# Gated cross-attention and an int8-style feed-forward: reordered openings of the halves, and gate weights held in PSUM

### Which function is being tuned?

```python
def layernorm(x): m = mean(x); v = var(x); return (x - m) / sqrt(v + 1e-5)
def attention(q, ctx):              # q (4, 512, 1024), ctx (4, 64, 1024), float32
    queries = rope(q @ Wq.T)        # 32 heads of 128
    keys, values = rope(ctx @ Wk.T), ctx @ Wv.T      # 8 heads, each used by 4 query heads
    attn = softmax(causal(queries @ keys.T / sqrt(128)))
    return (attn @ values) @ Wd.T
def quant(x, inv):                  # per row
    xs = x * inv; s = max(max(abs(xs)) / 127, 1e-8); return clip(round(xs / s), -127, 127), s
def ffn(x):                         # x as bfloat16
    qg, sg = quant(x, inv_gate); qu, su = quant(x, inv_up)
    gate = qg @ w_gate.T * sg * s_wgate; up = qu @ w_up.T * su * s_wup       # 512 wide
    inter = clip(silu(gate) * up, -10, 10) as bfloat16
    qi, si = quant(inter, inv_inter)
    return qi @ w_down.T * si * s_wdown
x = x + tanh(g_xattn) * attention(layernorm(x), ctx)
x = x + tanh(g_ffn) * ffn(layernorm(x))
```

### Which lines change?

The loads of token tiles 4 to 7 move ahead of two key stores, and the start's instruction lists of ScalarE, GpSimd and VectorE are reordered (the splits of the first query weights stand together, after the last key block's; the square roots stand before the first splits of Wd). Of the last four token turns of a half, three come one query chunk later and the last one chunk earlier. In a half's first group the first three value blocks stand in the third unit and the other three in the fourth behind its score, and ScalarE splits the next query weights after copying three value blocks. In the feed-forward part, the gate rows' weights are copied once into PSUM (896 of 1024 columns), VectorE multiplies those columns and GpSimd the last 128 (tiles 2 to 15); tanh(g_ffn) is multiplied once into the down weights' scales on ScalarE instead of once per tile on VectorE. `GCOLS` is `DIM - P`, 896.

```diff
--- before.py
+++ after.py
@@ -309,6 +311,7 @@
             return red_bank if unit % UNITS < UNITS - 2 else red
 
+        gate_scales = bank(2, 2)[:, P:DIM]
         small_scales = bank(2)[:, 0:16].rearrange("p (k n) -> p k n", k=2)
 
@@ -387,14 +390,14 @@
             load_kv(7, whole, kv_in[7])
             load_wq(0)
-            store_kv(4)
             load_x(4)
             load_x(5)
+            store_kv(4)
+            load_x(6)
+            load_x(7)
             sp.dma_start(gates[:, 0:1], g_att.partition_broadcast(P)).then_inc(gate_in, 16)
             sp.dma_start(gates[:, 1:2], g_ffn.partition_broadcast(P)).then_inc(gate_in, 16)
             store_kv(5)
-            load_x(6)
-            load_x(7)
             sp.dma_start(rope[:, :, KEYS:SEQ], rope_in[:, :, KEYS:SEQ]).then_inc(cst_in, 16)
             sp.dma_start(cst[:, C_MASK:C_ALL], consts[:, C_MASK:C_ALL]).then_inc(cst_in, 16)
@@ -657,25 +660,24 @@
                         values(gg - 1, 6)
                     queries(unit, 2)
-                    if not filled:
-                        turn_rows(half, 4)
                     queries(unit, 3)
                     if filled:
...
                         values(gg - 1, 7)
                     else:
-                        turn_rows(half, 5)
+                        turn_rows(half, 4)
                     queries(unit, 4)
                     if not filled:
+                        turn_rows(half, 5)
+                    queries(unit, 5)
+                    if filled:
+                        outputs(gg - 1, 0)
+                    else:
                         turn_rows(half, 6)
-                    queries(unit, 5)
-                    if filled:
-                        outputs(gg - 1, 0)
+                        turn_rows(half, 7)
                     queries(unit, 6)
                     if filled:
                         outputs(gg - 1, 1)
-                    else:
-                        turn_rows(half, 7)
                     queries(unit, 7)
                 if kind == 1:
@@ -713,22 +715,29 @@
                     if filled:
                         outputs(gg - 1, 12)
+                    else:
+                        values(gg, 0)
                     queries(unit, 5)
-                    values(gg, 0)
+                    values(gg, 0 if filled else 1)
                     queries(unit, 6)
-                    values(gg, 1)
+                    values(gg, 1 if filled else 2)
                     queries(unit, 7)
-                if kind == 3:
-                    if filled:
-                        outputs(gg - 1, 13)
+                if kind == 3 and not filled:
+                    for part in range(1, 4):
+                        queries(unit, part)
+                    score(unit - 1)
+                    for i in range(3):
+                        queries(unit, 4 + i)
+                        values(gg, 3 + i)
+                    queries(unit, 7)
+                if kind == 3 and filled:
+                    outputs(gg - 1, 13)
                     values(gg, 2)
                     queries(unit, 1)
-                    if filled:
-                        outputs(gg - 1, 14)
+                    outputs(gg - 1, 14)
                     values(gg, 3)
                     queries(unit, 2)
-                    if filled:
-                        outputs(gg - 1, 15)
+                    outputs(gg - 1, 15)
                     queries(unit, 3)
                     score(unit - 1)
@@ -995,10 +1004,26 @@
                     exponential(unit - 1)
                     copy_values(gg, 0)
-                    next_wq(unit, 0)
+                    if filled:
+                        next_wq(unit, 0)
                     copy_values(gg, 1)
+                    if not filled:
+                        copy_values(gg, 2)
+                        next_wq(unit, 0)
                     next_wq(unit, 1)
-                if kind == 3:
+                if kind == 3 and not filled:
+                    split_wd(VPG * gg + 3)
+                    split_wd(VPG * gg + 4)
+                    copy_probs(unit - 2)
+                    next_wq(unit, 2)
+                    exponential(unit - 1)
+                    copy_values(gg, 3)
+                    split_wd(VPG * gg + 5)
+                    copy_values(gg, 4)
+                    next_wq(unit, 3)
+                    split_wd(VPG * gg + 6)
+                    copy_values(gg, 5)
+                if kind == 3 and filled:
                     split_wd(VPG * gg + 3)
                     copy_values(gg, 2)
@@ -1066,6 +1093,10 @@
                     act.wait_ge(it_done, n - 1)
                 act.activation(sl[:, n % 2, :], go[:, n % 2, :], ACT.Silu).then_inc(sl_done, 1)
+
+            def down_columns():
+                act.wait_ge(fv_in, 32)
+                act.activation(v_sd[:, :], v_sd[:, :], ACT.Copy, scale=gates[:, 1:2]).then_inc(vd_done, 1)
 
             def last_outputs(half):
@@ -1134,18 +1165,16 @@
             split_kv(6, 1)
             copy_rows(0, 0)
-            split_wq(0, 0)
-            split_wq(0, 1)
             copy_rows(0, 1)
             split_kv(7, 0)
             split_kv(7, 1)
-            split_wq(0, 2)
-            split_wq(0, 3)
+            for k in range(4):
+                split_wq(0, k)
             copy_rows(0, 2)
             copy_rows(0, 3)
+            root(HTILES, slice(BT, HTILES))
             for v in range(WDS):
                 split_wd(v)
-            root(HTILES, slice(BT, HTILES))
             act.wait_ge(gate_in, 32)
             act.activation(gates[:, :], gates[:, :], ACT.Tanh).then_inc(gate_done, 1)
@@ -1167,6 +1196,8 @@
                 if there(s - 1):
                     silu(s - 1)
+                if s == 2:
+                    down_columns()
                 if s < 4:
                     deviations(1, 2 * s)
@@ -1233,8 +1264,11 @@
                         pool.dma_start(wu[:, :, :].rearrange("p c n -> p (c n)"), wu_t).then_inc(fw_in[1], 16)
                 if kind == 3:
-                    split_wd(VPG * gg + 3)
+                    if filled:
+                        split_wd(VPG * gg + 3)
                     add_turned(unit - 1)
+                    if not filled:
+                        split_wd(VPG * gg + 3)
                     split_wd(VPG * gg + 4)
                     next_wq(unit, 2)
@@ -1245,18 +1279,16 @@
             lower_kv(6)
             add_keys(4)
-            split_wq(0, 0)
-            split_wq(0, 1)
+            lower_kv(7)
             add_keys(5)
-            lower_kv(7)
-            split_wq(0, 2)
-            split_wq(0, 3)
+            for k in range(4):
+                split_wq(0, k)
             add_keys(6)
-            for v in range(WDS):
-                split_wd(v)
             add_keys(7)
             pool.wait_ge(kv_store[0], 16 * KVB // 2)
             pool.memset(kblk[:, :, :, :], 0.0).then_inc(k_set, 1)
+            for v in range(WDS):
+                split_wd(v)
             for half in range(HALVES):
                 for u in range(UNITS):
@@ -1272,6 +1304,11 @@
                     pool.wait_ge(tu_ps, n - 1)
                 pool.tensor_tensor(xu[:, n % 2, :], yb[:, n % 2, :], v_iu[:, :], ALU.mult).then_inc(xu_done, 1)
+
+            def scale_last(n):
+                pool.wait_ge(y_done, n + 1)
+                pool.wait_ge(tg_ps, n - 1)
+                pool.tensor_tensor(xg[:, n % 2, GCOLS:], yb[:, n % 2, GCOLS:], v_ig[:, GCOLS:], ALU.mult).then_inc(xp_done, 1)
 
             def gated(n):
@@ -1305,7 +1342,7 @@
                     add_rows(s - 4)
                 if there(s + 1):
-                    pool.wait_ge(xg_done, s + 2)
+                    scale_last(s + 1)
                     scale_up(s + 1)
 
@@ -1546,19 +1583,30 @@
                     if filled:
                         add(gg - 1, 12)
+                    else:
+                        lower_probs(unit - 2)
                     lower_values(gg, 0)
                     lower_values(gg, 1)
+                    if filled:
+                        lower_probs(unit - 2)
+                    else:
+                        lower_values(gg, 2)
+                if kind == 3 and not filled:
+                    turn_second(unit - 1)
+                    softmax_a(unit - 1)
                     lower_probs(unit - 2)
-                if kind == 3:
+                    turn_first(unit)
+                    lower_values(gg, 3)
+                    softmax_b(unit - 1)
+                    lower_values(gg, 4)
+                    lower_values(gg, 5)
+                if kind == 3 and filled:
                     turn_second(unit - 1)
-                    if filled:
-                        add(gg - 1, 13)
+                    add(gg - 1, 13)
                     lower_values(gg, 2)
-                    if filled:
-                        add(gg - 1, 14)
+                    add(gg - 1, 14)
                     lower_values(gg, 3)
-                    if filled:
```

(43 more changed lines are left out.)

### Where does the old version spend its time?

The page is one execution under the profiler, slowest core; times in us unless marked ns, Lnnn a source line. Parts: engine busy times, 40 slices in busy tenths (PEclk is TensorE's granted clock), DMA queues, the critical chain, the costliest instruction groups (busy, mean ns, idle before and its releaser), DMA issues.

```text
span 1502.0 us, 19112 instructions
## 1 busy us (share of the span) xinstructions
PE 1431.9 (95%) x7235; PEld 1169.7 (78%) x7248; DVE 1021.5 (68%) x1578; ACT 562.9 (37%) x863; POOL 611.3 (41%) x415
## 2 busy tenths in 40 slices
PE   7899999999999999998999999999999999987886
PEld 7778888888888888886878888888888888874443
DVE  5967575757576767667465757575666666677997
ACT  4424141414142423244542424232323223248985
POOL 3535252434343443430343434334344334334674
PEclk9999999999999999999999999999999999998999
DMA  8834343433425242438255242423333333473655
GB/s 298 244 79 116 75 112 73 108 84 87 105 70 122 61 115 73 105 80 264 65 145 141 74 104 62 102 71 91 80 93 78 93 85 93 100 223 127 127 116 96
DMA packets 327131, 166.52 MB, mean 111 GB/s; under 512 B 275200, under 2 KB 290048, under 8 KB 326656
## 3 DMA queue, kind: packets, MB, share of 16 engines
q1 hardware_dynamic: 324448, 154.29, 38.8%
q0 software_dynamic: 2592, 11.01, 4.5%
HBM read 132.74 MB, written 35.65 MB: 112 GB/s over the span
## 4 chain that ended last, share of the span: by engine, by line
PE 75%; DVE 13%; DMA 3%; ACT 2%; issue 2%; POOL 2%; SPq 2%; POOLq 0%; ACTq 0%; DVEq 0%
PE psum L558 15%; PE psum L560 15%; PE psum L559 15%; PE psum L612 7%; PE psum L647 7%; PE psum L648 7%; PE psum L649 7%; DVE psum L1577 2%; DVE vw_lo L1317 1%; DVE xg L1583 1%; DVE res L1621 1%; DMA wv_raw<-in_wv_t 1%; SPq L358 1%; POOL rot L1208 1%; DMA wd_raw<-in_wd_t 1%
## 5 line engine op out<-in xcount | busy, mean ns | idle before, releaser
L558 PE MATMUL psum<-xt_hi,wq_hi 128*128 128x512 f32 x1024 | 402.3, 393 | 2.0 <-DVE xt_lo L1317 2.0
L560 PE MATMUL psum<-xt_hi,wq_lo 128*128 128x512 f32 x1024 | 399.4, 390 | 0.0
L559 PE MATMUL psum<-xt_lo,wq_hi 128*128 128x512 f32 x1024 | 399.2, 390 | 0.0
L1180 POOL TENSOR_TENSOR wq_lo<-wq_raw,wq_hi 128x512 fp32r<-128x512 f32 x128 | 170.8, 1345 | 495.0 <-ACT wq_hi L909 495.0
L1478 DVE TENSOR_TENSOR acc<-psum,acc 128x512 f32<-128x512 f32 x224 | 151.5, 681 | 138.2 <-PE psum L649 138.2
L1208 POOL TENSOR_TENSOR rot<-rot 128x1024 f32<-128x1024 f32 x64 | 153.5, 2398 | 214.0 <-DVE rot L1421 213.2
L558 PEld LDWEIGHTS psum<-xt_hi,wq_hi 128*128 128x128 f32 x1024 | 192.9, 188 | 42.3 <-DVE xt_lo L1317 2.8
L560 PEld LDWEIGHTS psum<-xt_hi,wq_lo 128*128 128x128 f32 x1024 | 192.6, 188 | 40.5
L955 ACT ACTIVATE vw_hi<-psum 64x512 fp32r<-64x512 f32 x256 | 151.4, 591 | 193.6 <-PE psum L560 190.0
L559 PEld LDWEIGHTS psum<-xt_lo,wq_hi 128*128 128x128 f32 x1024 | 192.9, 188 | 39.3
L1317 DVE TENSOR_TENSOR vw_lo<-psum,vw_hi 64x512 fp32r<-64x512 f32 x256 | 175.8, 687 | 54.2 <-ACT vw_hi L955 48.0
(11 more groups left out here) (148 smaller groups left out, 1920.4 us busy)
## 6 DMA issues: line engine op xcount, KB each, us to landing
wq_raw<-in_wq_t SPq DMA_DIRECT2D x128, 256.0 KB, 4.3
wd_raw<-in_wd_t SPq DMA_DIRECT2D x128, 256.0 KB, 3.7
p_scratch<-prob SPq DMA_DIRECT2D x60, 256.0 KB, 2.0
pt_raw<-p_scratch SPq DMA_DIRECT2D x240, 64.0 KB, 2.5
acc<-in_x SPq DMA_DIRECT2D x16, 512.0 KB, 4.9
out_x<-acc SPq DMA_DIRECT2D x16, 512.0 KB, 4.1
xa<-out_x SPq DMA_DIRECT2D x16, 512.0 KB, 3.8
out_x<-res POOLq DMA_DIRECT2D x15, 512.0 KB, 5.5
```

Source lines behind the costliest of these rows:

```text
L558: pe.matmul(dst, a_hi, b_hi, start=start, stop=False)
L559: pe.matmul(dst, a_hi, b_lo, start=False, stop=False)
L560: return pe.matmul(dst, a_lo, b_hi, start=False, stop=stop)
L1180: pool.tensor_tensor(dst, full, hi.bitcast(F32), ALU.subtract).then_inc(done, 1)
```

### How fast was the old version?

| What | Before |
| --- | --- |
| Time, median of 3 | 1502.36 us (1499.65 to 1502.42) |
| Time of the profiled execution | 1503.76 us |
| Its span | 1502.0 us, TensorE's mean granted clock 0.993 |
| Busy: TensorE, VectorE, GpSimd, ScalarE | 95%, 68%, 41%, 37% |
| TensorE busy, 25 to 100 us | 65.7 of 75 us |
| TensorE busy, 700 to 800 us | 95.3 of 100 us, granted clock 0.93 in its second half |
| TensorE busy, 200 to 400 us | 200 of 200 us |
| Stretch 1425 to 1450 us (feed-forward): busy VectorE, ScalarE, TensorE, GpSimd | 24.6, 21.9, 20.2, 18.4 of 25 us |
| From one token tile's first row maximum to the next tile's, feed-forward | 8.02 us |
| ScalarE idle ahead of rounding the gate rows, 9 tiles of 1402 to 1475 us | 3.3 us |

### Faster or slower?

Faster: a run takes 1.0% less time than it did.

The changed kernel takes 1486.17 us (median of 4 runs, 1485.64 to 1490.73), the kernel before 1502.39 us (4 runs). The ratio is 0.9896, 95% interval 0.9882 to 0.9910: 16.2 us less. One execution of the kernel before, timed beside the first four experiments, was in a slow state (1624.67 us at a granted clock of 0.848) and is left out of every figure.

What follows compares the result with a forecast made beforehand. TensorE was taken to bound attention and VectorE the feed-forward token tiles. Second half's opening 5.5, start 4 and feed-forward net 4.5 (6.5 less 2) sum to 14 us off 1502.4: 1488.5 us, range 1482 to 1496.

Steps and rivals of the forecast that it cites:

- Opening of the second half of the tokens: Second half's opening: moving value blocks and ScalarE's copies removes most of 3.4 us wait and 2.8 us slow matmuls: 5.5 us.
- The way in which the forecast saw the kernel end slower: Last three value blocks and last token turns each open a new wait in both halves, feed-forward pace unchanged: about 1510 us.
- Start and turns: Start: earlier loads and roots and later turns hide most of 2.4 and 2.3 us waits, later query-weight splits help: 4 us.
- Feed-forward, in a tile: VectorE's scaling of 896 columns out of PSUM takes 1.1 us, 0.76 less; counted 0.65 us for ten tiles, 6.5 us.
- Feed-forward, ahead of the nine tiles that VectorE bounds: ScalarE's scaling of the down weights and VectorE's copy into PSUM, where ScalarE is the limit, cost 2 us.

Runs made afterwards that it cites:

- the first four experiments: Changed kernel with value blocks put back 1485.35 us, or third value block later 1487.65; kernel before with only start and turns 1493.03, or only feed-forward part 1496.18.

### Why was the prediction right, and where it was not?

The time, 1486.2 us, lies in the range, near the forecast 1488.5. The main cause of the 16.2 us: reordering the start and the token turns (the transposes of the late token tiles) alone took the kernel from 1502.6 to 1493.0 us (9.5), and the feed-forward part alone to 1496.2 us (6.4); the moved value blocks (the group's values times a block of Wd) brought nothing. That the sum of 14 us came out near is luck in part: one term was too large by some 5.5 us and two too small, by 5.5 and 1.9.

- Opening of the second half of the tokens: 5.5 us were forecast from moving the value blocks. This step failed. It looked at the half where TensorE waited 3.4 us for a value weight and not at the other half, which runs the same lists and had no such wait. With the blocks put back the changed kernel took 1485.35 us against 1486.17: the move gains only 2.6 us in the second half and costs 3.3 in the first. In both halves the third value block now comes while VectorE is still on the softmax of the unit before (a unit is a pair of query heads), and TensorE waits 2.1 us for its PSUM bank. Delaying that block by two query chunks only moved the wait to the next score (2.9 us, 1487.65 us in all). The way in which the forecast saw the kernel end slower had such a new wait in both halves; it named the last three blocks, and it was the third.
- Start and turns: 4 us were forecast, from the waits of 2.4 and 2.3 us at the token turns. Run alone, this part took 9.5 us off, 7.7 of them ahead of the first score. The term was too small by more than half: it counted little for the 3.0 us of waits at the last key blocks (1.7, 0.8, 0.5), and missed that VectorE's work before the turns was itself slowed by GpSimd. Two products of 128x4 took 0.94 and 1.18 us beside GpSimd's weight splits and 0.16 and 0.22 once those came later; what this is worth by itself was not run. With only the splits, key rows and low parts reordered that serve the last key blocks the kernel took 1501.3 us against 1502.4, which is within the noise: the turns came 1.4 us earlier, and slow matmuls behind them took that back. The turns in the second half gave 1 us, where TensorE's wait of 1.0 us for the last turned tile is gone.
- Feed-forward, in a tile: that the scaling gets faster with one operand in PSUM held, and so did its size, forecast at 1.1 us and measured at 1.09. Why it took 1.86 us before, the forecast did not say: it stood behind a GpSimd instruction, as the last section shows. A tile takes 7.26 us in place of 8.02; 0.65 us were forecast, 0.76 measured, and nine tiles give 6.8 us. Most of it is the operand's place: with the weights read from SBUF again and all else changed the tile takes 7.87 us and the kernel 1492.68 us.
- Feed-forward, ahead of the nine tiles that VectorE bounds: 2 us were to be given back by ScalarE's scaling of the down weights and VectorE's copy. This step failed. The stretch from the first tile's row maximum to the seventh's takes 55.2 us before, 54.8 with the feed-forward part alone and 56.0 in the changed kernel: 0.8 us at most, and 54.7 to 55.4 in the three kernels without the feed-forward part.
- What stays open: the first score came at 84.1 to 84.9 us in four traces with the new start and at 86.6 in the changed kernel's own, where token rows landed at 57.5 us against 56.4 with the start and turns alone; how often that happens was not measured. Of the start part's 9.5 us some 1 us is not located: the long stretch of the second half, which it does not touch, differs by as much between traces (542.6 to 544.4 us).

### What carries over to other kernels?

Where one list serves several passes, price a move in every pass, also in those that had no wait to lose. Waits ahead of the same mark can stand in series, so that one taken away reappears at the next; take the gain of a part from the mark behind the last of them. And where VectorE is the limit beside a busy GpSimd, look at which of its instructions read two SBUF operands: one of them put into PSUM was worth 0.61 of the 0.76 us saved in a tile here, more than fewer elements were, and GpSimd's work put elsewhere in time shortened them as well.

### What did the runs show of the hardware that was not expected?

VectorE's instructions with two SBUF operands wait for GpSimd's instruction in progress, in every size looked at here (128x4, 128x896, 128x1024). The normalising pass with one such operand is slowed too (2.34 us beside GpSimd, 0.81 alone). In the kernel before, a subtraction of 1024 columns on two SBUF operands takes 1.23 us when it starts while GpSimd is idle and 2.35 us when it starts right behind a GpSimd sum (that ran from 56.30 to 57.59 us). The gate rows' scaling does the same: 1.23 us in the first token tile, where GpSimd is idle, and 1.86 us in the tile at 1421 us. The timelines of VectorE and GpSimd show it:

```profile
44.13 1.23 DVE L1317 TENSOR_TENSOR wk_lo<-wk_raw,wk_hi 128x1024 fp32r<-128x1024 f32 x1 [1.33 <-ACT wk_hi L895]
...
56.30 1.29 POOL L1190 TENSOR_TENSOR xn<-xn,kv_b 128x512 f32<-128x512 f32 x1
56.32 2.35 DVE L1317 TENSOR_TENSOR wk_lo<-wk_raw,wk_hi 128x1024 fp32r<-128x1024 f32 x1
...
1345.01 1.23 DVE L1583 TENSOR_TENSOR xg<-yb,v_ig 128x1024 f32<-128x1024 bf16 x1
...
1420.90 1.16 POOL L1291 TENSOR_TENSOR xi<-ib,v_ii 128x512 f32<-128x512 bf16 x1
1421.29 1.86 DVE L1583 TENSOR_TENSOR xg<-yb,v_ig 128x1024 f32<-128x1024 bf16 x1
```

So the 1.86 us that the scaling took before are no pace of SBUF: GpSimd's instruction ended at 1422.06 us, and the pass ended 1.09 us later. In the changed kernel with the weights read from SBUF the pass of 896 columns started at 1418.17 us, GpSimd's instruction ended at 1418.92 us, and the pass ended 0.96 us later. Out of PSUM the pass overlaps the same GpSimd instruction (1412.78 to 1413.94 us) and takes 1.09 us. The Trainium skill, SBUF — State Buffer, section "SBUF: two separate sides", says that the port pair shared by the two engines is an exclusive lock, held for a whole instruction by whichever starts first; the trace agrees, with the 0.96 us of work left after GpSimd's end.

TensorE's clock did not fall at every wait. After 2.43 and 2.27 us of idle time in the start of the kernel before, the matmuls followed at 0.23 us and the granted clock was 1.00 from 50 to 100 us; after 2.60 us in the changed kernel nine of them came at about 0.43 us, that is at 1.2 GHz in place of 2.4, and the granted clock was 0.93 from 50 to 75 us. With only the key blocks' part of the start changed, waits of 2.34 and 2.27 us were each followed by matmuls 0.43 us apart (0.93 from 50 to 100 us). So the length of the wait alone does not tell these cases apart; what does was not tried.
